# A two-layer graph kernel on eight cores: the last own tiles, list blocks and late loads are placed anew

**Profiler page.** The page is one execution under the profiler, slowest core; times in us unless marked ns, Lnnn a source line. Parts: engine busy times, 40 slices in busy tenths (PEclk is TensorE's granted clock), DMA queues, the critical chain, the costliest instruction groups (busy, mean ns, idle before and its releaser), DMA issues.

```text
span 347.8 us, 3932 instructions; the slowest of 8 cores (339.0 to 347.8 us)
## 1 busy us (share of the span) xinstructions
PE 227.9 (66%) x1370; PEld 108.2 (31%) x1370; DVE 194.1 (56%) x410; ACT 88.1 (25%) x154; POOL 131.9 (38%) x155
## 2 busy tenths in 40 slices
PE   0274744597798219779708897759574986199960
PEld 0012100053153005234204343325243543168530
DVE  2217666542566425468606488564969996390232
ACT  2160946533332333231523114310000000000000
POOL 5002764017332603522523633751564687202101
PEclk9997665579589658969867989669988699569985
DMA  7999999999999999999999999999998899769400
GB/s 168 254 335 316 324 332 307 326 295 317 337 313 332 328 316 330 327 324 325 318 332 325 322 323 332 320 335 317 318 299 297 253 289 290 261 146 302 165 0 30
DMA packets 28139, 99.82 MB, mean 287 GB/s; under 512 B 3474, under 2 KB 3730, under 8 KB 28114
## 3 DMA queue, kind: packets, MB, share of 16 engines
q0 software_dynamic: 15936, 57.02, 51.7%
q1 hardware_dynamic: 12178, 42.49, 37.8%
HBM read 99.24 MB, written 0.26 MB: 286 GB/s over the span
## 4 chain that ended last, share of the span: by engine, by line
DMA 52%; PE 11%; another core or an unknown queue 11%; DVE 8%; issue 7%; SPq 4%; ACT 2%; POOL 2%; POOLq 1%; DVEq 0%; ACTq 0%
DMA gathered_rows<-adj_part,list_of_quarters 39%; DMA own_ring<-adj_own 13%; PE acc_groups L397 8%; DVE turned_rows L628 5%; SPq L353 2%; ACT rhs_layer_by_run L574 1%; SPq L345 1%; PE acc_own L388 1%; ACT x_own L555 1%; POOL gathered_rows L922 1%; SPq L346 1%; PE acc_layer L476 1%; PE end_z L450 1%; DVE in_tile L687 1%
## 5 line engine op out<-in xcount | busy, mean ns | idle before, releaser
L628 DVE STREAM_TRANSPOSE turned_rows<-gathered_rows 128x1024 f32<-128x1024 f32 x96 | 116.7, 1234 | 76.8 <-DMA gathered_rows<-adj_part,list_of_quarters 65.2
L922 POOL DMA_INDIRECT gathered_rows<-adj_part,list_of_quarters x96 | 92.9, 967 | 162.0 <-DVE turned_rows L628 96.3
L397 PE MATMUL acc_groups<-turned_rows,rhs_layer_by_run 128*64 128x256 f32 (+1 forms) x832 | 106.8, 410 | 43.9 <-DVE turned_rows L628 43.6
L388 PE MATMUL acc_own<-own_ring,rhs_layer 128*64 128x512 f32 x256 | 87.7, 789 | 37.0 <-DMA own_ring<-adj_own 35.2
L555 ACT ACTIVATE x_own<-own_ring 128x1024 bf16<-128x1024 f32 x64 | 67.6, 1056 | 121.6 <-DMA own_ring<-adj_own 116.5
L397 PEld LDWEIGHTS acc_groups<-turned_rows,rhs_layer_by_run 128*64 128x64 f32 x832 | 64.2, 155 | 96.7 <-DVE turned_rows L628 52.1
L388 PEld LDWEIGHTS acc_own<-own_ring,rhs_layer 128*64 128x64 f32 x256 | 17.5, 165 | 73.5 <-DMA own_ring<-adj_own 47.4
L563 ACT ACTIVATE acc_sb<-acc_groups 128x256 f32<-128x256 f32 x6 | 2.3, 380 | 92.1 <-PE acc_groups L397 57.9
L945 POOL DMA_INDIRECT adj_late<-adj_own,list x12 | 11.4, 952 | 15.0 <-PE acc_layer L476 11.7
L956 POOL TENSOR_TENSOR powered<-to_power,minus_half 128x4 f32<-128x4 f32 (+1 forms) x8 | 9.6, 1201 | 15.5 <-DVE to_power L771 15.4
L936 POOL DMA_INDIRECT x_listed<-x_rows,list x12 | 11.5, 956 | 3.7 <-issue 3.0
(11 more groups left out here) (98 smaller groups left out, 114.3 us busy)
## 6 DMA issues: line engine op xcount, KB each, us to landing
own_ring<-adj_own SPq DMA_DIRECT2D x64, 512.0 KB
own_ring<-adj_own_own SPq DMA_DIRECT2D x8, 512.0 KB
gathered_rows<-adj_part,list_of_quarters POOLq DMA_INDIRECT x96
turned_rows<-u_tiles SPq DMA_DIRECT2D x2, 512.0 KB, 17.3
turned_rows<-x_tiles SPq DMA_DIRECT2D x2, 512.0 KB, 18.2
turned_rows<-u_tiles SPq DMA_DIRECT2D x1, 768.0 KB, 9.3
turned_rows<-x_tiles SPq DMA_DIRECT2D x1, 768.0 KB, 12.2
turned_rows<-u_tiles SPq DMA_DIRECT2D x1, 256.0 KB, 3.0
```

Of the source, the lines that this page charges most:

```text
L388: last = nc.tensor.matmul(acc_own[half * D:(half + 1) * D, :], rhs0[:, t, :], own_tile(t)[:, half * HALF:(half + 1) * HALF], start=(t == 0 ...
L397: last = nc.tensor.matmul(acc_groups[g % 2][half * D:(half + 1) * D, rows], rhs0_by_run[:, NB * e + i, :], turned[:, u % TURN_SLOTS, QUART ...
L628: nc.vector.transpose(turned[:, u % TURN_SLOTS, :, Q * q:Q * (q + 1)], ring[:, m % RING, :].rearrange("p (b j) -> p b j", j=Q)).then_inc(t ...
L922: nc.gpsimd.indirect_dma_start(out=ring[:, m % RING, :], out_offset=None, in_=rows, in_offset=bass.IndirectOffsetOnAxis(ap=idx_quarter[:, ...
```

**Starting point.**

- time, median of 3: 350.0 us
- the profiled execution: time, span of its slowest core: 349.57 us, 347.8 us
- spans of cores 0 to 3: 347.4, 347.8, 347.8, 344.8 us
- spans of cores 4 to 7: 340.0, 344.1, 339.0, 339.5 us
- busy, of the span of core 2: TensorE 66%, VectorE 56%, GpSimd 38%, ScalarE 25%
- moved by DMA: 99.82 MB, mean 287 GB/s

**Task.**

```python
def _L0_gnn_ref(x, adj, u):
    keep = (u >= 0.1).astype(x.dtype)
    return jnp.matmul(adj, x * keep / (1.0 - 0.1))

def _L1_gnn_ref(x, adj_matrix, W, b):
    a = adj_matrix + jnp.eye(n)
    degree = jnp.sum(a, axis=1)
    d_is = jnp.power(degree, -0.5)          # 0 where the degree is 0
    a_norm = d_is[:, None] * a * d_is[None, :]
    return jnp.maximum(a_norm @ (x @ W + b), 0.0)

x = _layernorm(x + _L0_gnn_ref(x, adj, L0_gnn_u))
x = _layernorm(x + _L1_gnn_ref(x, adj, L1_gnn_W, L1_gnn_b))
```

**Patch.** Own tiles: the table that ties own tiles to batches lets tile 57 come with batch 50 and tile 63 with batch 57 (53 and 62 before). The last list block starts 4 batches behind its last own tile, not 1, and the last two blocks have a step of two batches at two places. Group 4 (last batch 79): its late gathers are issued at batch 83 (77 before), its fold stays at 84, absorption and powers move from 86 to 91, normalising from 88 to 93 and late products from 90 to 94. Late rows of the last group go into two slots of the gather ring, each as soon as its batch (85, 86) is turned, and their gathers stand at batch 86 instead of 93; two slots of `late` were used before. Own-own loads wait for the landing of gathers 88 to 95, one each, instead of for batches turned (90 to 96). The dump of ScalarE's sum moves from x1_own to hd_own, so that x_own can be loaded behind own tile 48.

```diff
@@ -30,7 +30,7 @@
 LIST_FROM = [sum(LIST_BLOCKS[:i]) for i in range(len(LIST_BLOCKS) + 1)]
 CLOSED_TILES = [2, 4, 6, 8, 10, 10]
 PART = 4
-OWN_BY_BATCH = [(0, 10), (5, 17), (21, 30), (37, 45), (53, 57), (62, 63)]
+OWN_BY_BATCH = [(0, 10), (5, 17), (21, 30), (37, 45), (50, 57), (57, 63)]
 PE_EXTRAS_AT, POOL_EXTRAS_AT = 85, 92
 X_SLOTS = 3
 UNIT_PARTS = 4
@@ -39,9 +39,13 @@
 PARTS_AT_LAST = (0, 1, 2, 3)
 FINISH_MIXED = (-4, 5, 6, 8, 9)
 FINISH_ALONE = (-2, 7, 9, 11, 12)
-FINISH_LAST_BUT_ONE = (-2, 5, 7, 9, 11)
+FINISH_LAST_BUT_ONE = (4, 5, 12, 14, 15)
+LAST_LATE_AT = 86
+LAST_LATE_BATCH = 85
 OWN_FINISH_FROM = (66, 74)
-OWN_LATE_AT = (90, 90, 92, 92, 94, 94, 96, 96)
+OWN_LATE_FROM = 88
+X_OWN_AFTER = 48
+LAST_LIST_BEHIND = 4
 
 fp32 = mybir.dt.float32
 int32, bf16 = mybir.dt.int32, mybir.dt.bfloat16
@@ -75,11 +79,11 @@
             after_own[last_of_block] += [item for step in steps for item in step] + [("gather", m) for m in range(RING)]
         else:
             start = own_by_batch.index(last_of_block) if last_of_block in own_by_batch else own_by_batch.index(last_of_block + 1)
-            at = start + 1
+            at = start + (1 if i < len(LIST_BLOCKS) - 1 else LAST_LIST_BEHIND)
             for n, step in enumerate(steps):
                 after_batch[at].extend(step)
                 closed_at[i] = at
-                at += 2 if i == len(LIST_BLOCKS) - 1 and n in (0, len(steps) - 2) else 1
+                at += 2 if i >= len(LIST_BLOCKS) - 2 and n in (0, len(parts_of(i)) + 1) else 1
     for own, pieces in MASK_AFTER.items():
         after_own[own] += [("mask", i) for i in pieces]
     for own, e in QUARTERED_AFTER.items():
@@ -112,7 +116,7 @@
             for s in range(GROUP_TILES):
                 after_batch[min(last + late + s, batches - 2)].append(("late", g, s))
         else:
-            after_batch[batches - 3] += late_gathers
+            after_batch[LAST_LATE_AT] += late_gathers
 
     plan = [("mask", 0)]
 
@@ -211,7 +215,7 @@
         y_listed = sb("y_listed", [P, ST, D])
         total = hd_own
 
-        spare = x1_own[:].rearrange("p t d -> p (t d)").bitcast(bf16)[:, 0:OWN]
+        spare = hd_own[:].rearrange("p t d -> p (t d)").bitcast(bf16)[:, 0:OWN]
 
         ident = sb("ident", [P, P])
         fold0 = sb("fold0", [P, D + 1])
@@ -279,6 +283,7 @@
         quartered_even, quartered_odd = sem("quartered_even"), sem("quartered_odd")
         own_in = [sem(f"own_in{i}") for i in range(OWN_SLOTS)]
         gathered = [sem(f"gathered{i}") for i in range(RING)]
+        last_late_in = [sem(f"last_late_in{i}") for i in range(ST)]
         late_in = [sem(f"late_in{i}") for i in range(LATE_SLOTS)]
         x_listed_in = [sem(f"x_listed_in{i}") for i in range(X_SLOTS)]
         w_in, x_own_in, not_own_in, out_done = (sem(n) for n in ("w_in", "x_own_in", "not_own_in", "out_done"))
@@ -307,6 +312,14 @@
         def own_tile_in(t):
             return own_in[t % OWN_SLOTS], 16 * (t // OWN_SLOTS + 1)
 
+        def late_tile(tile):
+            s = tile - ST * (SURE_GROUPS - 1)
+            return late[:, tile % LATE_SLOTS, :] if s < 0 else ring[:, LAST_LATE_BATCH % RING + s, :]
+
+        def late_tile_in(tile):
+            s = tile - ST * (SURE_GROUPS - 1)
+            return (late_in[tile % LATE_SLOTS], 16 * (tile // LATE_SLOTS + 1)) if s < 0 else (last_late_in[s], 16)
+
         def run_copy(e, a, r):
             to, source = PER_PART * e + RUN * r, PER_PART * e + RUN * a
             return rhs0_by_run[Q * a:Q * (a + 1), to:to + RUN, :], rhs0[Q * r:Q * (r + 1), source:source + RUN, :]
@@ -357,15 +370,16 @@
                 load_own(t, adj_own[P * t:P * (t + 1), :])
                 for i in PIECE_AFTER.get(t, []):
                     piece(i)
+                if t == X_OWN_AFTER:
+                    sp.dma_start(x1_own[:], x_own).then_inc(x_own_in, 16)
                 if t == 2:
                     sp.dma_start(not_own_sb[:], not_own).then_inc(not_own_in, 16)
                     sp.dma_start(wb[0:D, :], w).then_inc(w_in, 16)
                     sp.dma_start(wb[D:D + 1, :], b).then_inc(w_in, 16)
-            sp.wait_ge(sized, KT)
-            sp.dma_start(x1_own[:], x_own).then_inc(x_own_in, 16)
 
             for t in range(OT):
-                sp.wait_ge(transposed, OWN_LATE_AT[t])
+                m = OWN_LATE_FROM + t
+                sp.wait_ge(gathered[m % RING], 16 * (m // RING + 1))
                 load_own(KT + t, adj_own_own[:, t, :])
 
             for part in range(2):
@@ -471,10 +485,10 @@
 
                 tile = ST * g + s
                 pe.wait_ge(hd_made, finish_index("group", g) + 1)
-                pe.wait_ge(late_in[tile % LATE_SLOTS], 16 * (tile // LATE_SLOTS + 1))
+                pe.wait_ge(*late_tile_in(tile))
                 for half in range(2):
                     last = nc.tensor.matmul(acc1[half * D:(half + 1) * D, :], hd_listed[:, g % 2, s, :],
-                                            late[:, tile % LATE_SLOTS, half * HALF:(half + 1) * HALF],
+                                            late_tile(tile)[:, half * HALF:(half + 1) * HALF],
                                             start=(tile == 0), stop=False)
                 last.then_inc(late_done, 1)
 
@@ -939,11 +953,14 @@
             def gather_late(g, s):
 
                 tile = ST * g + s
-                if tile >= LATE_SLOTS:
+                if g == SURE_GROUPS - 1:
+
+                    pool.wait_ge(transposed, LAST_LATE_BATCH + s + 1)
+                elif tile >= LATE_SLOTS:
 
                     pool.wait_ge(late_done, tile - LATE_SLOTS + 1)
-                nc.gpsimd.indirect_dma_start(out=late[:, tile % LATE_SLOTS, :], out_offset=None, in_=adj_own,
-                                             in_offset=rows_of(tile)).then_inc(late_in[tile % LATE_SLOTS], 16)
+                nc.gpsimd.indirect_dma_start(out=late_tile(tile), out_offset=None, in_=adj_own,
+                                             in_offset=rows_of(tile)).then_inc(late_tile_in(tile)[0], 16)
 
             def powers(kind, k):
 
```

**Forecast.** Most of the kernel was taken as bound by transfers, the slower die after 255 us by TensorE. Terms of 3.8 + 1.0 + 1.9 = 6.7 us took 350.0 to 343.3 us, expected between 338.5 and 348.5 us.

**Outcome.** Run time went up by 1.0%.

The kernel got slower: 355.64 us (353.97 to 356.85 in four runs) beside 350.34 us for the kernel before on the same chip; the ratio is 1.0105, with a 95% interval of 1.0076 to 1.0134, so 3.7 us more. Some executions of any kernel here are disturbed and a per cent or more longer, so all ratios compare undisturbed ones alone, while the medians are over all. In the profiled execution the cores of die 0 need 350.7 to 353.1 us (median 351.4, before 347.6), those of die 1 342.9 to 345.3 us (median 344.8, before 339.7). Die 0 still sets the time.

The account below looks back on a forecast made before the run.

Parts of the forecast that it names:

- the list and own tiles bring up to 1.9 us: Transfer dip at 268 to 274 us, DMA share 0.69: filling it was worth up to 1.9 us.
- with the absorption of group 4 at batch 91 the next unit starts at the end of the fold, 3.8 us earlier: After group 4's fold on the slower die: next unit starts at 300.93 instead of 304.73, 3.8 us off the end.
- batches 87 to 91 are turned meanwhile: VectorE before the next unit: turns these batches while TensorE works on group 4; part of the 3.8 us step.
- own-own loads only keep the earlier start from running into a wait: Loads move into the transfer gap at 304 to 310 us, DMA share 0.42; no term of their own in the sum.
- the moved late rows are free because they land before they are wanted: Late rows in ring slots move into the gap at 304 to 310 us, only preventing a wait; no term of their own.
- TensorE's clock stays higher, 1.0 us: Unit behind the gap, clock 0.52: without the gap about 2 us could be saved, half of it counted.
- The strongest way to the other side: Starved gathers and shared bandwidth delay batch 87 and the last batch past TensorE being free: 352 us; slower given 0.06.

Follow-up runs that it names:

- the last three kernels: Kernel after with late gathers back behind batch 93, 1.0001; with own-own loads back too, 0.9932; kernel after unchanged, 1.0089 (ratios to the kernel before).
- the first four: Kernel after with own-own loads put back, 350.96 us; without TensorE's guarded block, 345.62; kernel before with own-own loads early, 350.38; with group 4's finish moved, 347.86.

**Why the prediction was wrong.**

The main cause of the slowdown is two parts of the change that start work early in the shadow of TensorE's next to last group. The last group's two late gathers behind batch 86 cost 3.1 us: with them put back behind batch 93 alone the kernel took 348.57 us, a ratio of 1.0001 (0.9969 to 1.0032) to the kernel before, beside 1.0089 (1.0050 to 1.0127) for the whole change on that chip. The own-own loads that follow landed gathers cost 2.4 us: with them put back too it took 345.91 us, 0.9932 (0.9882 to 0.9982). The split depends on the order: with the own-own loads alone put back, on another chip, the kernel took 350.96 us beside 347.38 us, with runs too few for an interval. The forecast was 343.3 us, 6.7 us faster; the whole change measured 1.0105 times the kernel before, 3.7 us slower.

- **That the list and own tiles bring up to 1.9 us: borne out, though not shown alone.** The unit of batches 72 to 79 starts 1.6 us earlier in the median of the slower die (284.1 to 282.5 us, but later on one of its cores), the DMA share at 268 to 274 us rose from 0.69 to 0.87, and with the two costly parts out the kernel was 0.68% or 2.4 us faster than before. In that kernel the other parts of the change were in too.
- **That with the absorption of group 4 at batch 91 the next unit starts at the end of the fold, 3.8 us earlier: wrong, the step that carried most of the sum.** The kernel before with the finish of group 4 moved and nothing else took 347.86 us, 1.0013 (0.9989 to 1.0037) of the kernel before. Batch 87 was turned early, and TensorE still idled for 3.50 us behind the fold. What it waits for stands in its own program, between the fold and the next unit: a load of the tile count and a jump over a block for more than 12 listed tiles, behind which instructions must be fetched. The kernel after without that block went from the eviction to the next unit in 1.5 us instead of about 8. The profile names the turned rows because their event came last among those that it shows. The Trainium skill, in "Runtime: NRT & Kernel Launch", section "Instruction fetch mechanics", says that a taken branch to a target outside the resident pages forces a DMA fetch before execution goes on; the trace agrees, with one packet of 16 KB that starts 2.6 us ahead of the unit. How the wait up to that packet is shared by the load of the count, the jump and the fetch, no run here shows.
- **That batches 87 to 91 are turned meanwhile: wrong but for batch 87.** There are two buffers of turned rows, so batch 88 needs the one that the unit of batches 72 to 79 reads. VectorE stopped at 294.0 and went on at 303.06, when that unit was done.
- **That own-own loads only keep the earlier start from running into a wait: wrong.** They were issued from 288.88 us on core 0, not in the transfer gap at 304 to 310 us, and kept the queues full while TensorE's instructions had to be fetched. From the fold's end to the start of the instruction packet 1.0 to 1.4 us became 3.3 to 4.9 us on the slower die, and from the eviction to the next unit 5.5 us became 8.1 us. The kernel before with only these loads early showed the same gap, 7.5 to 8.5 us, and took 350.38 us beside 347.38 us. The sum had no term for it: idle transfer queues looked like waste, and the instruction fetch went through just such queues (on core 2 before, 28% busy from 301 to 304.7 us; on core 0 after, full up to the packet).
- **That the moved late rows are free because they land before they are wanted: wrong.** What they delay isn't what waits for them. On the slower die the unit of batches 72 to 79 is finished only 1.4 to 4.2 us behind the end of GpSimd's row of indirect gathers, and two more issues at 1.25 us each lengthened the unit from 15.5 to 18.2 us. With the two gathers put back it took 15.4 us. The prediction took that unit's length from the records of its matmuls, 7.23 us, and so didn't see that it was the bottleneck of the stretch: it was evicted 14.8 us after its start, at 299.31 us.
- **That TensorE's clock stays higher, 1.0 us: no gain.** The gap didn't close, the granted clock at 304 to 310 us was 0.50 beside 0.52, and the time from the start of the unit behind the gap to the end stayed at 42.6 us in the median (42.7 before).
- **The strongest way to the other side, 352 us by shared bandwidth and starved gathers:** the direction was right and the own-own loads had a part in it, but not on the path named: batch 87 was in time. The last gather did arrive later, but on the slower die VectorE alone waited for it, 1.1 to 3.6 us, and TensorE didn't. On the faster die batch 95 was turned at 312 to 313 us instead of 302, TensorE waited 1.8 to 3.8 us for it, and its cores went from 339.7 to 344.8 us in the median. That die doesn't set the time.

Open is why TensorE needs 4.5 to 8.9 us for each of the last two quarters of that unit (cores 0 to 2 of the kernel after) instead of 1.7 while GpSimd issues gathers, and on one die only. The clock isn't the reason: it is 1.00 on core 0 up to 296.9 us, when the third quarter had run for 6.9 us, and it fell 6.1 us ahead of the unit's end. Nor is a lack of instructions: no packet of them moves on that core from 276 to 308.4 us. No run here separates the issues themselves from the transfers that they start, or from the profiler's own traffic.

**What to carry to other kernels.**

Before filling an idle stretch of the DMA queues, ask what used its idleness: here it was an instruction fetch behind a jump, whose packet started 2 to 4 us later once the queues were full. Where an engine resumes late, check the instructions that stand between its last and its next work in the program, and check the end of a matmul group by the engine that waits for it (eviction, buffer reuse), not by the matmul records. An early issue on an engine that is off the path isn't free either: two gathers issued 15 us earlier cost 3.1 us, through TensorE.

**What was not expected of the hardware.**

- TensorE on the slower die took 15 to 16 us (17 to 19 us with the late gathers behind batch 86) for a unit that takes 7 to 10 us on the other, and its end followed GpSimd's last indirect gather by 1.4 to 4.2 us in all nine kernels. Which die is the slower one changed (cores 0 to 3 in the runs of the result and in the last three kernels, cores 4 to 7 in the first four).
- The same cores lose semaphore events in the trace between about 40 and 300 us, which is why releasers there often read "remote": before and after, 3376 to 3624 of them are kept on each core of that die and 4204 to 4208 on the other. The slow stretch hides in just these cores.
- From the fold over the load of the tile count, the jump and the instruction fetch to the next unit TensorE idled 3.7 to 3.9 us with queues mostly idle (slower die before) and 5.9 to 8.8 us with full ones (slower die after 5.9 to 7.5 us, faster die before 6.7 to 8.8 us). Without them the kernel with all of the change took 345.62 us, 0.9961 (0.9925 to 0.9998) of the kernel before on its chip.
